# Issuing the two context loads from ScalarE's DMA queue instead of SyncE's, in a cross-attention sequence kernel

**Profiler page.** How to read it: one execution, slowest core, us unless ns; L and a number is a source line. 1 busy time by engine, 2 the same in 40 slices (tenths; PEclk the granted TensorE clock), 3 DMA queues, 4 the chain that set the end, 5 groups by cost and what they waited for, 6 DMA issues and landing times.

```text
span 549.7 us, 12531 instructions; the slowest of 8 cores (542.3 to 549.7 us)
## 1 busy us (share of the span) xinstructions
PE 508.9 (93%) x4260; PEld 439.4 (80%) x4260; DVE 397.7 (72%) x791; ACT 336.4 (61%) x880; POOL 144.4 (26%) x201
## 2 busy tenths in 40 slices
PE   0499999999999989999999999999999999999974
PEld 0398978788998878889988887789987878889863
DVE  1568868786758769885767788886558678894755
ACT  2439678874557738775639658784358467774401
POOL 2103030134032332323314216224532230235110
PEclk9999999999999989999999999999999999999968
DMA  6622553231343232411342233221332121240200
GB/s 182 227 78 78 148 176 112 86 106 72 91 144 110 79 115 78 136 49 39 124 166 77 77 107 98 97 78 69 99 123 79 39 78 40 78 135 2 68 0 17
DMA packets 14989, 51.59 MB, mean 94 GB/s; under 512 B 1792, under 2 KB 2016, under 8 KB 14928
## 3 DMA queue, kind: packets, MB, share of 16 engines
q1 hardware_dynamic: 14928, 50.80, 29.0%
HBM read 50.57 MB, written 0.23 MB: 92 GB/s over the span
## 4 chain that ended last, share of the span: by engine, by line
PE 74%; DVE 9%; ACT 5%; issue 5%; DMA 4%; POOL 1%; SPq 0%; DVEq 0%; POOLq 0%; ACTq 0%
PE ps L559 9%; PE ps L545 8%; PE ps L726 8%; PE ps L547 7%; PE ps L546 7%; PE ps L750 7%; PE ps L586 6%; PE ps L592 5%; PE ps L587 5%; ACT probs L854 3%; DMA values<-ctx_t 2%; PE ps L574 2%; PE ps L573 2%; DMA stage<-weights 2%; PE ps L672 2%
## 5 line engine op out<-in xcount | busy, mean ns | idle before, releaser
L521 POOL TENSOR_TENSOR w_low<-stage,w_high 128x256 fp32r<-128x256 f32 x136 | 104.1, 796 | 256.9 <-ACT w_high L845 249.6
L854 ACT ACTIVATE probs<-ps,minus_max 112x112 f32<-112x112 f32 (+1 forms) x258 | 116.5, 500 | 36.3 <-DVE minus_max L1080 29.5
L845 ACT ACTIVATE w_high<-stage 128x1024 fp32r<-128x1024 f32 x78 | 82.7, 1072 | 26.0 <-DMA stage<-weights 12.7
L1080 DVE TENSOR_REDUCE minus_max<-ps 112x2 f32<-112x750 f32 x64 | 58.3, 933 | 13.3 <-PE ps L726 12.5
L586 PE MATMUL ps<-hT_high,w_high 128*128 128x224 f32 x256 | 65.4, 280 | 2.6 <-ACT values L845 1.4
L559 PEld LDWEIGHTS ps<-ident,probs 112*125 112x125 f32 (+1 forms) x518 | 59.5, 175 | 10.1 <-issue 8.2
L559 PE MATMUL ps<-ident,probs 112*125 112x112 f32 (+1 forms) x518 | 64.6, 271 | 1.9 <-DVE probs L1091 0.8
L587 PE MATMUL ps<-hT_high,w_low 128*128 128x224 f32 x256 | 64.6, 277 | 0.0
L854 ACT ACTIVATION_READ_ACCUMULATOR probs<-ps,minus_max 112x1 f32 x258 | 61.6, 242 | 0.0
L1018 DVE TENSOR_TENSOR w_low<-stage,w_high 128x1024 fp32r<-128x1024 f32 x44 | 54.8, 1252 | 7.2 <-ACT w_high L845 7.0
L545 PE MATMUL ps<-w_high,g_high 128*112 128x256 f32 x192 | 55.2, 288 | 0.1
(11 more groups left out here) (137 smaller groups left out, 1082.7 us busy)
## 6 DMA issues: line engine op xcount, KB each, us to landing
stage<-weights SPq DMA_DIRECT2D x78, 512.0 KB, 3.6
event_rows<-rows SPq DMA_DIRECT2D x14, 384.0 KB, 4.7
probs<-weights SPq DMA_DIRECT2D x4, 512.0 KB, 10.8
values<-ctx_t SPq DMA_DIRECT2D x2, 376.0 KB, 10.9
values<-weights SPq DMA_DIRECT2D x1, 512.0 KB, 11.3
kT<-weights SPq DMA_DIRECT2D x1, 512.0 KB, 11.9
X<-x SPq DMA_DIRECT2D x1, 224.0 KB, 2.9
out<-values SPq DMA_DIRECT2D x2, 112.0 KB, 1.9
```

The costliest lines, as they stand in the source:

```text
L521: last = nc.gpsimd.tensor_tensor(WL[:, slot_of(n), cc], stages[stage_of(n)][:, cc], WH[:, slot_of(n), cc].bitcast(F32), ALU.subtract)
L845: return nc.scalar.activation(o, i, ACT.Copy)
L854: last = nc.scalar.activation(p, s, ACT.Exp, bias=least, scale=scale, accum_out=total)
```

**Starting point.**

| | before |
|---|---|
| median of 3 runs | 551.93 us (551.79 to 551.98) |
| the profiled execution's own time | 551.43 us |
| its span, slowest core (core 3) | 549.7 us |
| spans of the 8 cores | 542.3 to 549.7 us |
| TensorE busy | 508.9 us (93%) |
| VectorE / ScalarE / GpSimd busy | 397.7 (72%) / 336.4 (61%) / 144.4 us (26%) |
| DMA | 51.59 MB, mean 94 GB/s |
| share of DMA in the chain that ended last | 4% |

**Reference program.**

```python
# x: (16, 112, 256), context: (16, 375, 192), all float32; 4 layers, 16 heads of 64
for i in range(4):
    h = _ln(x, ln1_g[i], ln1_b[i])
    q, k, v = jnp.split(h @ w_qkv[i], 3, axis=-1)
    x = _mha(_heads(q), _heads(k), _heads(v)) @ w_sa_o[i] + b_sa_o[i] + x
    h = _ln(x, ln2_g[i], ln2_b[i])
    q = h @ w_q[i]
    k, v = jnp.split(context @ w_kv[i], 2, axis=-1)
    x = _mha(_heads(q), _heads(k), _heads(v)) @ w_ca_o[i] + b_ca_o[i] + x
    h = _ln(x, ln3_g[i], ln3_b[i])
    x = gelu(h @ w_ff1[i] + b_ff1[i]) @ w_ff2[i] + b_ff2[i] + x
# then one gated state update: tok = context @ W_proj + b_proj, attention of x over tok,
# gates u and r, candidate, new state, layer norm
```

**Patch.** SyncE no longer issues the two context loads; the words `ctx.1` and `ctx.0` leave its list, and all that stood behind them moves up. ScalarE issues both on its own DMA queue, sample 1 first, ahead of its first wait. The transfers, their destinations, their semaphores and the order of every engine's computing jobs are the same.

```diff
 SP_WORDS = (
-    "x w.0.ca_v.0 rows.0 ctx.1 w.0.ca_v.1 ctx.0 w.0.sa_q.0 w.0.sa_k.0 w.0.sa_k.1 w.0.sa_q.1 w.0.sa_v.0 w.0.sa_v.1 "
...
+    "x w.0.ca_v.0 rows.0 w.0.ca_v.1 w.0.sa_q.0 w.0.sa_k.0 w.0.sa_k.1 w.0.sa_q.1 w.0.sa_v.0 w.0.sa_v.1 w.0.ca_k.0 "
...
@@ -472,9 +472,6 @@
                 if kind == "x":
                     sp.dma_start(X[:, :, :].rearrange("p b d -> p (b d)"), x).then_inc(x_in, 16)
                     sp.dma_start(cols[:, :], cols_in).then_inc(cols_loaded, 16)
-                elif kind == "ctx":
-                    b = job[1]
-                    sp.dma_start(craw[b].rearrange("p a s -> p (a s)"), ctx_t[b]).then_inc(ctx_in[b], 16)
                 elif kind == "w":
                     n = W_AT[job[1:]]
                     if stage_use(n) > 1:
@@ -854,6 +851,8 @@
                     last = nc.scalar.activation(p, s, ACT.Exp, bias=least, scale=scale, accum_out=total)
                 last.then_inc(freeing(job), 1)
 
+            for b in (1, 0):
+                nc.scalar.dma_start(craw[b].rearrange("p a s -> p (a s)"), ctx_t[b]).then_inc(ctx_in[b], 16)
             act.wait_ge(consts_set, 3)
             for job in ACT_ORDER:
                 kind = job[0]
```

**Outcome.** New time over old: 1.0034, so close to no change.

The changed kernel is slower: 554.14 us (median of 20 runs) against 551.95 us for the kernel before (median of 20 runs beside it), a ratio of 1.0034 with a 95% interval of 1.0019 to 1.0050, or some 1.9 us. Every ratio here leaves out the runs in which one die of the chip ran at a lower clock; each of the two kernels had one such run, near 600 us.

A forecast was written before the change was run, and what follows sets the result against it. The prediction took TensorE's start to be bound by load arrivals, through the second context load. TensorE was to start 2.5 to 4.2 us earlier, a shift carried to the end: 551.9 minus 3.4 gives 548.5 us, range 546.4 to 551.0.

The forecast's parts named there:

- That the start of TensorE decides the time: After its first context projection TensorE runs almost without a gap, so the earlier start carries to the end: 3.4 us.
- That the second weight half becomes the last arrival: At kernel start, the last load TensorE needs becomes the second weight half, landing between 14.2 and 15.95 us.
- a copy and 2.5 us: After the second weight half lands: ScalarE's copy, 1.06 us, then 2.5 from weight split to TensorE, starting at 17.8 to 19.5.
- The norm rows may slip by 1 to 2 us: At kernel start, the norm rows, landed at 10.90 us before, land 1 to 2 us later because more bytes compete.
- VectorE's chain behind them, some 6 us of work: Between the norm rows' landing and TensorE's start, VectorE has some 6 us of work.
- sum of 18.8 us: TensorE's start by way of the norm rows: landing at 10.90, slip of 1 to 2, VectorE's some 6 us; about 18.8.
- The case for no gain: At kernel start, shared bandwidth delays norm rows to near 15.5 us; VectorE's chain ends about 22, time stays at 552.
- Filled bandwidth: From 4 to 8 us, filling DMA engines busy for 0.58 at 177 GB/s moves up to 0.6 MB forward, 1.8 us.

**Why the prediction was wrong.**

The prediction was 548.5 us, 3.4 us faster; the changed kernel took 554.14 against 551.95, 1.9 us slower. The main cause is that the 752 KB of context now go ahead of the state (`x`), the first weight half (`ca_v.0`) and the norm rows (`rows.0`, needed to normalise the state) on the same DMA engines. The weight half and the norm rows are used some 2.5 us later, and TensorE's first context projection follows them: 20.57 us before, 22.18 after, in the mean of the cores.

- **That the start of TensorE decides the time** was right. Over the kernels tried the difference in time follows, within about 1 us, the difference in that start: +1.6 us at the start and +1.9 in time after the change, +1.5 and +2.5 with the contexts first on SyncE's queue, +2.9 and +2.8 with them held back until the state landed, +6.4 and +7.5 until the norm rows landed, +0.2 and +0.5 with both moved and VectorE's context split waiting for one of ScalarE's two context copies in place of both, -1.9 and -2.0 with that shorter wait in the kernel before, -0.2 and +0.2 with one context moved. The last two were run on another chip.
- **That the second weight half becomes the last arrival** was the wrong step. The prediction let TensorE start a copy and 2.5 us after that block's landing, which it put between 14.2 and 15.95 us. The landing came inside these bounds, at 15.2 us on the slowest core, but nothing waited for it: ScalarE took the block at 16.02, without idle time. ScalarE gets to it late because it is held by the first weight half and by the transpose of the normalised state. On the slowest core these are VectorE's two waits on that path (who waited for what, us in total, times, longest); the first, for the norm rows, is where the chain begins:

```profile
DVE x_normed L1039 <- DMA event_rows<-rows: 5.7, 1, 5.7
DVE ctxT L1011 <- ACT ctxT L842: 3.1, 1, 3.1
```

- **"The norm rows may slip by 1 to 2 us"** was too small: 2.5 us in the mean (10.03 to 12.53), 2.9 between the slowest cores (10.90 to 13.78). The bytes in front were not counted: the rows were given 1 to 2 us without a sum. The first weight half slipped as much, from 8.30 to 10.85.
- **"VectorE's chain behind them, some 6 us of work"** was the costliest mistake, because it took busy time for a chain. From the use of the norm rows to TensorE's start the slowest core needs 9.5 us (13.78 to 23.30). Most of the first 4.2 us is not VectorE's: it normalises, and then follow the transpose on TensorE, copy of it on ScalarE, copy of the second weight half, copies of the second context; only at 17.98 does VectorE, which waits for both context copies, go on. The prediction's sum of 18.8 us is thus short twice on the slowest core: 3.5 us in the chain and about 1 us in the slip (10.9, 2.9 and 9.5 give the 23.3 that was measured). The trace before had ScalarE in this path too. VectorE waited 5.0 us for its context copies, while ScalarE's copy of the second context had waited only 0.49 us for its load:

```profile
DVE ctxT L1012 <- ACT ctxT L845: 5.0, 1, 5.0
```

```profile
16.04 0.92 ACT L845 ACTIVATE ctxT<-values 128x376 fp32r<-128x376 f32 x2 [0.49 <-DMA values<-ctx_t]
```

Even with the rows at 10.90 as before, this chain of 9.5 us, less the 0.4 us of the collision told below, ends at about 20.0 us. That is an estimate from these rows: 2.0 us earlier than the 21.98 of before, and less than the 2.5 to 4.2 that were predicted.

- **The case for no gain** named the right mechanism, shared bandwidth that delays the norm rows, but asked that they land near 15.5 us. By an estimate in means of the cores, the chain took 9.65 us (12.53 to 22.18), so a use at 10.9 us is the break-even (20.57 less 9.65), hardly later than the 10.03 of before. A time slower by more than 0.2%, as measured, had been given 7%.
- **Filled bandwidth** came true and was worth nothing to this start. From 4 to 8 us the slowest core moved 231 GB/s in place of 177; from 8 to 12 it moved 178 in place of 230. Over 16 us it was 201 against 204. In each pair of neighbouring cores the slower one moved as much as before in these 16 us (198 GB/s against 199 in the mean), and the faster one 269 against 251: what more was moved did not go to the cores that set the time.
- **The queue** has no part in it that these runs show. With both contexts first of all loads, but on SyncE's queue, the time was 1.0046 (1.0027 to 1.0065) of the kernel before, with both first on ScalarE's 1.0034 (1.0019 to 1.0050). In the Trainium skill, "DMA: Bandwidth & Descriptors", section "Issuing engines are not separate DMA queues", it says that DMAs started by different engines run on the same 16 DMA engines and interleave, and that a second issuer saves only issue time. These two runs agree.
- **The order is what costs**, also without VectorE's wait for both of ScalarE's context copies. With the contexts on ScalarE's queue but held back until the norm rows had landed, the norm rows were used at 9.88 us, as early as before, though the weight blocks behind them stood as early as after the change. With VectorE's wait cut to one copy in both kernels, TensorE began at 18.63 us with the order of before and at 20.72 with the moved loads, and the times were 0.9964 (0.9944 to 0.9983) and 1.0009 (0.9993 to 1.0026) of the unedited kernel before, each measured beside it on the same chip.

A smaller part of the loss is a collision. The late norm rows also delay GpSimd's split of the first weight half and the bias addition behind it, and the addition now runs while VectorE splits the context (0.95 us in place of 0.55 for that operation on the slowest core): from the context split to TensorE's start it takes 5.38 us in the mean in place of 4.96, 0.4 us of the 1.6. The difference between the start's 1.6 us and the time's 1.9 is less than the scatter of the starts. The mean over the cores of their spans, over many runs, stands nearer to the start: 548.8 us in 19 runs of the changed kernel against 547.1 in 24 of the kernel before, 1.7 us (these two were not taken side by side).

**What to carry to other kernels.**

At the start of a kernel every load that is issued early takes bandwidth from all others, whatever queue it stands in; so a load with a long chain of work behind it should stand in front of one with a short chain, and a load should move forward only by what its own wait shows. Of the orders tried here that of the kernel before lost to none; no run tried another order of the heads among themselves. Before moving it, follow the chain behind each of the loads that it will overtake through all engines, waits included: busy time of one engine says 6 us where the chain takes 9.5. And look at waits that count completions out of order, as here `b + 1` where sample 1 comes first; cutting that one wait made the kernel before 0.36% faster.

**What the runs showed of the hardware.**

- Operations of VectorE with two inputs in on-chip memory took longer while GpSimd worked. After the change the context subtraction of 128x376 took 0.95 us beside a GpSimd addition and 0.54 alone; the addition took 0.73 in both kernels. With VectorE's wait cut, the subtraction of 64x376 took 0.97 in place of 0.55, and GpSimd's four pieces of 128x256 took 5.23 in place of 2.78. The Trainium skill, "SBUF — State Buffer", section "Who interferes with whom", states that such a VectorE instruction contends with a GpSimd instruction that reads that memory; the rows agree.
- In each pair of neighbouring cores (0 and 1, 2 and 3, 4 and 5, 6 and 7) one core moved much less in the first 16 us: before the change 195 to 204 GB/s on cores 0, 3, 5 and 6 against 240 to 259 on the others, after it 195 to 201 on cores 1, 3, 5 and 6 against 267 to 270. The starts follow: 21.5 to 22.5 us against 18.3 to 20.0 before, 23.3 to 24.0 against 19.8 to 21.6 after. The slowest core of the profiled execution is one of the slower of a pair in both. Why one of two falls behind was not tried.
- With several loads under way, an issue itself took longer. Before the change SyncE's issue of the second context took 2.80 us, where each of the six issues ahead of it took 0.38 to 0.43. Why was not tried:

```profile
3.84 2.80 SPq L477 DMA_DIRECT2D values<-ctx_t  x1
```
